# A one-hot made by scalar_tensor_tensor in place of a two-scalar tensor_scalar, in a graph layer with residual and norm

**Trace summary.** How to read it: one execution, slowest core, us unless ns; L and a number is a source line. 1 busy time by engine, 2 the same in 40 slices (tenths; PEclk the granted TensorE clock), 3 DMA queues, 4 the chain that set the end, 5 groups by cost and what they waited for, 6 DMA issues and landing times.

```text
span 2675.3 us, 58973 instructions
## 1 busy us (share of the span) xinstructions
PE 2566.5 (96%) x11594; PEld 2039.2 (76%) x11595; DVE 2379.3 (89%) x4353; ACT 1508.2 (56%) x2743; POOL 1172.4 (44%) x1463
## 2 busy tenths in 40 slices
PE   2999999999999999999999999999999999998869
PEld 1777877877888778778778887788888888876547
DVE  4899999999999999999999999999999999976526
ACT  2565656656666665656566665656565555544314
POOL 4444444443444444444444444344434434577760
PEclk9999999999999999999999999999999999999969
DMA  4334333333343333333333334333433433455431
GB/s 122 109 120 130 123 126 127 123 130 119 126 126 127 127 122 130 119 130 121 128 124 125 127 122 130 119 130 119 129 121 121 127 119 118 139 150 143 129 111 62
DMA packets 223602, 330.95 MB, mean 124 GB/s; under 512 B 92278, under 2 KB 92778, under 8 KB 223338
## 3 DMA queue, kind: packets, MB, share of 16 engines
q1 hardware_dynamic: 128186, 103.55, 13.8%
q0 software_dynamic: 36848, 120.34, 13.3%
q10 hardware_dynamic: 58304, 104.79, 11.6%
HBM read 225.93 MB, written 102.60 MB: 123 GB/s over the span
## 4 chain that ended last, share of the span: by engine, by line
PE 88%; POOL 4%; issue 4%; POOLq 1%; DVE 1%; DMA 0%; SPq 0%; ACT 0%; DVEq 0%
PE bank L877 39%; PE bank L890 38%; PE bank L863 6%; PE bank L855 3%; POOL lo_hi L443 1%; POOL w_stage L464 1%; POOL nbr L433 1%; PE bank L851 1%; PE bank L835 1%; PE bank L822 1%; POOL more_onehot L469 1%; POOLq L291 0%; POOLq L287 0%; POOL more_src L459 0%; POOLq L260 0%
## 5 line engine op out<-in xcount | busy, mean ns | idle before, releaser
L433 POOL DMA_INDIRECT nbr<-in_x_dram,edges_in x391 | 460.7, 1178 | 1030.3 <-issue 635.5
L538 ACT ACTIVATE relu_f<-bank,b_col 128x512 f32<-128x512 f32 x392 | 269.6, 688 | 843.0 <-PE bank L877 843.0
L443 POOL TENSOR_TENSOR lo_hi<-nbr,hi_lo 64x512 fp32r<-64x512 f32 x391 | 503.3, 1287 | 336.3 <-ACT lo_hi L518 332.2
L890 PE MATMUL bank<-w_hi,r_hi 128*128 128x512 f32 x1564 | 649.4, 415 | 0.0
L877 PE MATMUL bank<-ht_hi,w_hi 128*128 128x512 f32 x1568 | 631.6, 403 | 2.3 <-DVE ht_lo L757 0.5
L877 PE MATMUL bank<-ht_lo,w_hi 128*128 128x512 f32 x1568 | 621.8, 397 | 0.0
L877 PE MATMUL bank<-ht_hi,w_lo 128*128 128x512 f32 x1568 | 621.5, 396 | 0.0
L890 PE MATMUL bank<-w_hi,r_lo 128*128 128x512 f32 x1564 | 618.1, 395 | 0.0
L890 PE MATMUL bank<-w_lo,r_hi 128*128 128x512 f32 x1564 | 616.8, 394 | 0.0
L713 DVE TENSOR_SCALAR onehot<-iota_f,base_of,edges_in 128x128 fp32r<-128x128 f32 x391 | 422.3, 1080 | 4.5 <-DMA edges_in<-edge_pairs 4.5
L738 DVE TENSOR_TENSOR h_rows<-bank,x_rows 128x512 f32<-128x512 f32 x391 | 267.4, 684 | 124.6 <-PE bank L851 99.5
(11 more groups left out here) (95 smaller groups left out, 2901.7 us busy)
## 6 DMA issues: line engine op xcount, KB each, us to landing
x_rows<-in_x_dram SPq DMA_DIRECT2D x391, 256.0 KB, 2.7
out_dram<-o_mem ACTq DMA_DIRECT2D x390, 256.0 KB, 2.1
edges_in<-edge_pairs SPq DMA_DIRECT2D x778, 0.5 KB
nbr<-in_x_dram,edges_in POOLq DMA_INDIRECT x391, 4.0
w_stage<-in_L_gnn_W_dram ACTq DMA_DIRECT2D x2, 1024.0 KB, 5.4
w_stage<-in_x_dram,more_src POOLq DMA_INDIRECT x64, 3.4
more_in<-edge_pairs SPq DMA_DIRECT2D x32, 2.0 KB, 2.1
b_rows<-in_L_gnn_b_dram ACTq DMA_DIRECT2D x1, 256.0 KB, 7.0
```

What stands on the lines that cost most here:

```text
L433: pool.indirect_dma_start(nbr[i][:], None, x, bass.IndirectOffsetOnAxis(ap=edges_in[i][:, 0:1], axis=0)).then_inc(nbr_in[i], 16)
L443: nc.gpsimd.tensor_tensor(lo_hi[i % 2][0:half_p, :], nbr[i][0:half_p, :], hi_lo[i % 2][0:half_p, :].bitcast(F32), ALU.subtract).then_inc(l ...
L538: nc.scalar.activation(relu_f[i % 2][:, 0:n], l1_ps[i % 2][:, 0:n], ACT.Relu, bias=b1_col[:, i:i + 1]).then_inc(relu_done, 1)
L890: ins = nc.tensor.matmul(l2_ps[i % 2][:], r[:, k, i * P:(i + 1) * P], w[:, k, :], start=(t == 0 and k == 0), stop=(t == 2 and k == kb_n - 1))
```

**Starting point.**

- Time, median of 3: 2676.31 us (2675.79 to 2676.99)
- Span of the profiled execution: 2675.3 us
- PE busy: 2566.5 us, 96%
- DVE busy: 2379.3 us, 89%
- ACT busy: 1508.2 us, 56%
- POOL busy: 1172.4 us, 44%
- The one-hot, L713, on DVE: 391 times, 422.3 us, mean 1080 ns
- Chain that ended last: PE 88%, POOL 4%, issue 4%, DVE 1%

**Computes.**

```python
# x: (50000, 512) f32; src, dst: (25000,) int32, dst sorted and denser at low nodes; W1, W2: 512x512
agg = segment_sum(x[src], dst, num_segments=50000)
h = x + agg
y = relu(h @ W1 + b1) @ W2 + b2
out = layernorm(x + y, axis=-1)
```

**Patch.** VectorE's one-hot is made by another instruction. Before, both the tile's base and the edge's node were per-partition scalars; now the base is the scalar and the node is a second tensor input, one column broadcast to 128. The values and the type of the output are the same, and so are waits and signals.

```diff
-                V.tensor_scalar(onehot[i % 2][:], iota_f[:],
-                                base_of[:, bass.ds(tile_no(tile), 1)],
-                                edges_in[i][:, 1:2].bitcast(F32), ALU.add, ALU.is_equal).then_inc(onehot_done, 1)
+                V.scalar_tensor_tensor(out=onehot[i % 2][:], in0=iota_f[:],
+                                       scalar=base_of[:, bass.ds(tile_no(tile), 1)],
+                                       in1=edges_in[i][:, 1:2].bitcast(F32).to_broadcast([P, P]),
+                                       op0=ALU.add, op1=ALU.is_equal).then_inc(onehot_done, 1)
```

**After the run.** The kernel needs nearly the same time, 0.18% more.

| | before | after |
|---|---|---|
| Time, median | 2676.40 us (20 runs, 2673.86 to 2678.36) | 2680.94 us (20 runs, 2678.19 to 2683.43) |
| Ratio to before | | 1.0018, 95% interval 1.0011 to 1.0024 |
| Span of the profiled execution | 2675.3 us | 2678.4 us |
| DVE busy | 2379.3 us | 2383.9 us |
| The one-hot, mean | 1080 ns | 1090 ns |

What follows compares the result with a forecast made beforehand. The prediction took TensorE to bound the kernel almost without a gap, with VectorE's saving nearly all off the path. It summed 2676.3 - 1 = about 2675 us, and predicted 2675.3 us, between 2669 and 2679.5 us.

Steps and rivals of the forecast that it cites:

- the one-hot's long mean of 1.08 us: VectorE's one-hot, one per tile: about 0.75 us of its 1.08 us mean is time waiting for GpSimd.
- like the other two-input operations: New one-hot on VectorE: modelled on h_rows, 0.3 to 0.4 us for 128 columns, if it does not wait for GpSimd.
- VectorE would shed 270 us: VectorE's busy time over 391 tiles: about 0.7 x 391 = 270 us less, falling to some 2100 us.
- nothing of this lies on the path: Steady stretch, 1200 to 1800 us: TensorE busy 599.44 of 600 us, so at most 0.56 us to give back.
- room up to 1.38 us per one-hot: VectorE, busy 571.82 of 600 us: the new form makes the kernel slower only above 1.38 us per tile.
- the strongest way to the other side: Broadcast operand and register-addressed scalar slow the one-hot; at 1.5 us VectorE bounds, adding 47 us, 2723 us; slower end's chance 0.05.
- the waits for GpSimd at the end of the run: Tail: TensorE's 42 us of waits for GpSimd's gathers and one-hots, not shortened by the change; 1 us allowed.

**Why the prediction was wrong.**

It forecast no change in effect (2675.3 us, range 2669 to 2679.5) and the kernel took 2680.94 us against 2676.40 us before, outside the range and slower by 0.18% (0.11 to 0.24%).

**The main cause.** The one-hot waits for GpSimd's subtraction lo_hi in either form, and once that ends, the new form still needs 0.15 us where the old one needed 0.09 us. These 0.06 us pass down VectorE's closely packed chain to the low part of the transposed features, ht_lo, for which TensorE waits at each change of groups: the distance from the last matmul of layer 2 to the first of layer 1 grew there from 0.660 to 0.717 us, 81 times in the steady stretch (the 325 tiles from tile 20 to tile 345), 4.6 us of the 4.75 us by which this stretch grew. With the new form cut to 64 columns the kernel took 2676.7 us, as before; with the old form widened to 240 columns it took 2681.6 us, as after. In that last kernel the same distance explains 2.4 of the 4.7 us by which the steady stretch grew; the rest, mostly in layer 2, stays open. The new form passes one column where the old one passes two in the same time: from 64 to 128 columns the new form's rest behind lo_hi went from 0.085 to 0.152 us, about 1 ns a column, and from 128 to 240 columns the old form's went from 0.086 to 0.144 us, about 0.5 ns a column.

Point by point:

- *That the one-hot's long mean of 1.08 us was mostly a wait for GpSimd* was right. With its tensor input taken from PSUM (which leaves the aggregate nearly empty, and the order of the instructions as it is) the old form took 0.40 us beside the same GpSimd work.
- *That the new form would not wait, "like the other two-input operations", and that VectorE would shed 270 us* was wrong, and this step failed first. The operation it was likened to, h_rows, reads one of its tensors from PSUM. The new form reads both from SBUF and waited as long as the old (mean 1090 ns); with one of them from PSUM it took 342 ns. The operation to look at was hi_lo, with both inputs in SBUF. In the trace before it mostly starts when lo_hi has ended and takes 0.69 us. But in 5 of 391 tiles the one-hot started ahead of lo_hi and was short, hi_lo ran beside lo_hi, and hi_lo took 1.66 to 1.73 us. The timeline of the kernel before near 740 us has one of them:

```profile
739.41 0.34 DVE L713 TENSOR_SCALAR onehot<-iota_f,base_of,edges_in 128x128 fp32r<-128x128 f32 x1
...
739.67 1.28 POOL L443 TENSOR_TENSOR lo_hi<-nbr,hi_lo 64x512 fp32r<-64x512 f32 x1 [0.21 <-ACT lo_hi L518]
...
739.78 1.72 DVE L721 TENSOR_TENSOR hi_lo<-nbr,lo_hi 64x512 fp32r<-64x512 f32 x1
```

So the trace before already showed that an operation with two tensors in SBUF waits for lo_hi, and that a wait taken from the one-hot goes to hi_lo. With the one-hot's tensor input in PSUM hi_lo waited on most tiles (mean 1329 instead of 703 ns).

- *That nothing of this lies on the path, as TensorE could give back at most 0.56 us in 600* was wrong, and it is the step that put the time outside the range. It is the reading of 599.44 busy us in 600. A matmul's row lasts 0.40 us while the next one starts after 0.23 us, so a stall of up to 0.17 us leaves no idle time between rows. Read from starts, TensorE lost (0.660 - 0.51) x 81 = 12 us in the steady stretch already before the change. With the one-hot's wait taken away (its tensor input in PSUM), that stretch shrank by 16.5 us (12 in the gap between groups, 4.5 in the first layer-1 pass of a group, 2.592 instead of 2.648 us) and the whole kernel took 2658.4 us.
- *That VectorE had room up to 1.38 us per one-hot* was wrong for the same reason. The room was taken from a busy share (571.82 of 600 us), but 22 of the other 28 us are gaps of 0.03 to 0.11 us between one instruction and the next, and after 0.06 us more, 4.5 us were lost.
- *That the new form might take longer and make the kernel slower* was named as the strongest way to the other side, and it is the way it went, by another route than it was priced: not 0.12 us on every tile (47 us in all), but 0.06 us that TensorE feels at every fourth.
- *That the waits for GpSimd at the end of the run hardly change, with 1 us allowed for them in the sum*, the runs leave open. The stretch from tile 345 to 390 was 2.9 us shorter in the one trace after (400.9 and 398.0 us), and whether the change did that stays open. GpSimd's copy of the base per tile got longer, from 191 to 252 ns, and was a suspect; with the copy left out of the changed kernel, the steady stretch stayed at 2070.0 us (2070.3 with it), and 10 of the 11 us that this kernel gained came from the last 45 tiles.

The page "SBUF — State Buffer" of the Trainium skill, section "SBUF: two separate sides", says that VectorE and GpSimd share a pair of SBUF ports as an exclusive lock, and that VectorE takes part in it both in a 2-port mode and with two SBUF inputs, the latter only against GpSimd operations that read SBUF. The traces agree: waits of about 0.7 us in both forms with their tensors in SBUF, none with the old form's only tensor or one of the new form's two in PSUM (401 and 342 ns).

The page "VectorE: DVE Perf Modes" of the Trainium skill, section "Mode 2×_2P — use both read ports for one tensor", says that an fp32 tensor_scalar gets two results a cycle from it. The traces agree in the rest behind lo_hi: 0.144 us for 240 columns in the old form, and about as much, 0.152 us, for 128 in the new.

**What to carry to other kernels.**

An instruction's mean duration can be mostly a wait for another engine; compare its end with the end of what runs beside it, and cost only what it still has to do after that, here 0.09 against 0.15 us. Before calling an engine's time free, measure the starts of the critical engine's instructions at the places where it depends on the other, not its busy share, which hid 12 us here. A two-input operation is a model for another only if both read their inputs from the same memories.

**What the runs showed of the hardware that was not expected.**

- With no GpSimd work beside it, in the last tiles, the one-hot took 0.34 us on 128 columns in both forms, so a comparison of the two alone shows no difference. The slower pass is there even so: the new form took 0.28 us on 64 columns, the old one 0.40 us on 240. By an estimate from these times, 0.06 us for 64 columns more in the new form and for 112 more in the old, the new form spends some 0.21 us and the old some 0.28 us on everything but the columns. Behind a wait only the pass counts, 0.09 against 0.15 us: what is left is the pass and about 0.02 us more, as if the start-up were over by the time the wait ends. That reading fits all five kernels with such a wait but was not tested by itself.
- Taking a wait for the shared path from one instruction handed it on to the next that reads two tensors from SBUF (hi_lo, 703 to 1329 ns), and from there to GpSimd's copy (191 to 624 ns). VectorE's busy time moved by only 19 us (2379.3 to 2360.4), and still 18.5 us of time were gained, since less was left to do behind lo_hi: 0.58 us to the start of y_mem instead of 0.84 us.
- A GpSimd copy of one column per tile, with rows of 252 ns in the mean, was worth 10 us in the last 45 tiles of the changed kernel (388.1 instead of 398.0 us), where GpSimd's own chain is what TensorE waits for.
